# A second contraction pass with 64 of V's columns, issued behind the transposes

## What was changed

The contraction of a unit is cut in two functions. The first pass (high part of `pT`) waits for ACT's copy alone and uses all 128 columns of `vs[:, j, head, :]`. The second pass (low part of `pT`) waits for DVE, uses only the 64 columns of V's high part, and writes partitions 0 to 63 of `O`; the product of the two low parts is no longer in the sum. In most units the unit's four transposes now stand between the two passes, and the scores come behind the second; in the third unit of each group the four transposes of `turn_out` stand between them. The count of matmuls and their moving columns stay as they were.

```diff
-            def contract(b, u):
+            def contract_hi(b, u):
 
                 n, g, j, head = UNITS * b + u, u // NB, u % NB, u // (2 * NB)
                 if g == 0:
                     pe.wait_ge(v_ready, NB * b + j + 1)
                 if j == 0 and some(GROUPS * b + g):
                     pe.wait_ge(o_copied, GROUPS * b + g)
+                pe.wait_ge(p_hi, n + 1)
+                pe.matmul(O[:], vs[:, j, head, :], pT[:, u % PT, 0, :],
+                          start=j == 0, stop=j == NB - 1)
+
+            def contract_lo(b, u):
+
+                n, j, head = UNITS * b + u, u % NB, u // (2 * NB)
                 pe.wait_ge(p_lo, n + 1)
-                for part in range(2):
-                    mm = pe.matmul(O[:], vs[:, j, head, :], pT[:, u % PT, part, :],
-                                   start=(j == 0 and part == 0), stop=(j == NB - 1 and part == 1))
-                mm.then_inc(contracted, 1)
+                pe.matmul(O[:HD, :], vs[:, j, head, :HD], pT[:, u % PT, 1, :],
+                          start=False, stop=j == NB - 1,
+                          skip_group_check=j == NB - 1).then_inc(contracted, 1)
...
                         turn_probs(b, u)
                         score_ahead(b, u, last)
-                        contract(b, u - LAG)
+                        contract_hi(b, u - LAG)
                         if u == LAG and not first:
                             turn_out(b - 1, GROUPS - 1, before(b, u, True, last))
                         if u > LAG:
                             turn_out(b, u // NB - 1, before(b, u, True, last))
+                        contract_lo(b, u - LAG)
                         continue
-                    if u >= LAG:
-                        contract(b, u - LAG)
-                    elif not first:
-                        contract(b - 1, UNITS - LAG + u)
+                    ended = (b, u - LAG) if u >= LAG else (b - 1, UNITS - LAG + u)
+                    if u >= LAG or not first:
+                        contract_hi(*ended)
                     turn_probs(b, u)
+                    if u >= LAG or not first:
+                        contract_lo(*ended)
                     score_ahead(b, u, last)
                     fill(b, u, last)
```

More of the change, by code:

```diff
@@ L605, in _ @@
             for u in range(UNITS - LAG, UNITS):
-                contract(B - 1, u)
+                contract_hi(B - 1, u)
+                contract_lo(B - 1, u)
             turn_out(B - 1, GROUPS - 1, (y_copied, GROUPS * B - 1))
```

## The computation

```python
h = jnp.maximum(_layernorm(x, axis=-1), 0.0)          # x: 16 x 1024 x 512, float32
q = (h @ Wq + bq).reshape(b, n, H, HD)                # H = 8, HD = 64
k = (h @ Wk + bk).reshape(b, n, H, HD)
v = (h @ Wv + bv).reshape(b, n, H, HD)
scores = jnp.einsum('bihd,bjhd->bhij', q, k) / jnp.sqrt(jnp.float32(HD))
mask = jnp.where(adj == 0, jnp.float32(-1000000000.0), jnp.float32(0.0))
weights = jax.nn.softmax(scores + mask[None, None, :, :], axis=-1)
out = jnp.einsum('bhij,bjhd->bihd', weights, v)
x = x + out.reshape(b, n, H * HD)
```

## Baseline

| | us |
|---|---|
| time, median of 3 runs (lowest, highest) | 4194.33 (4191.17, 4195.89) |
| span of the profiled execution | 4186.6 |
| PE busy with matmuls | 4080.4 (97%) |
| PE busy with weight loads (PEld, beside the matmuls) | 3370.6 (81%) |
| DVE busy | 3120.0 (75%) |
| ACT busy | 3149.6 (75%) |
| POOL busy | 1287.4 (31%) |

### Profiler output for the unedited kernel

One profiled execution on the slowest core, in us unless ns is written; L12 is line 12 of the kernel. 1 busy time (PEld: TensorE's weight loads), 2 busy tenths in 40 slices (PEclk: granted clock), 3 DMA queues, 4 the chain that ended last, 5 costly groups with the idle time before them and its releaser, 6 DMA issues.

```text
span 4186.6 us, 77847 instructions
## 1 busy us (share of the span) xinstructions
PE 4080.4 (97%) x22528; PEld 3370.6 (81%) x22528; DVE 3120.0 (75%) x5128; ACT 3149.6 (75%) x5642; POOL 1287.4 (31%) x1665
## 2 busy tenths in 40 slices
PE   7999999999999999999999999999999999999998
PEld 6888888888787887878878788788887888888887
DVE  6877868778687786777867677676777768767677
ACT  5877868778687786867868688686886868868687
POOL 4233332333323333223333233332332322333222
PEclk9999999999999999999999999999999999999999
DMA  5221212212222221122212122121221212212111
GB/s 176 72 73 56 81 48 75 66 57 83 61 60 67 65 77 59 59 67 76 66 59 71 54 76 66 59 79 47 76 72 54 82 48 71 83 44 83 46 51 31
DMA packets 219598, 282.56 MB, mean 67 GB/s; under 512 B 12305, under 2 KB 143377, under 8 KB 210577
## 3 DMA queue, kind: packets, MB, share of 16 engines
q1 hardware_dynamic: 219152, 277.14, 21.9%
HBM read 172.23 MB, written 37.75 MB: 50 GB/s over the span
## 4 chain that ended last, share of the span: by engine, by line
PE 89%; DVE 4%; issue 3%; ACT 2%; DMA 1%; POOL 1%; DVEq 0%; SPq 0%; POOLq 0%; ACTq 0%
PE O L538 21%; PE T L525 19%; PE misc L483 17%; PE S L513 10%; PE S L514 10%; PE misc L496 8%; PE misc L546 3%; DVE pT L796 2%; PE misc L462 1%; ACT pT L633 1%; DVE qA L772 1%; DMA xln<-in_x 1%; ACT qA L664 1%; DVE S L790 1%; DVE hT L762 0%
## 5 line engine op out<-in xcount | busy, mean ns | idle before, releaser
L796 DVE TENSOR_TENSOR pT<-T,pT 128x512 fp32r<-128x512 f32 x2048 | 1412.4, 690 | 831.1 <-ACT pT L633 808.8
L633 ACT CAST pT<-T 128x512 fp32r<-128x512 f32 x2048 | 1192.7, 589 | 711.0 <-PE T L525 676.1
L538 PE MATMUL O<-pT,vs 128*128 128x512 f32 x4096 | 1366.0, 415 | 60.0 <-DVE pT L796 46.0
L790 DVE CUSTOM_DVE_ANT_0 S<-S,mask 128x1024 f32<-128x1024 f32 x1024 | 1252.3, 1223 | 5.9 <-PE S L514 4.3
L525 PEld LDWEIGHTS T<-ident,probs 128*128 128x128 f32 x8192 | 1013.9, 140 | 258.4 <-ACT probs L641 0.3
L525 PE MATMUL T<-ident,probs 128*128 128x128 f32 x8192 | 1210.1, 272 | 0.0
L641 ACT ACTIVATE probs<-S,negmax 128x1024 f32<-128x1024 f32 x1024 | 1152.6, 1126 | 8.5 <-DVE negmax L790 5.3
L538 PEld LDWEIGHTS O<-pT,vs 128*128 128x128 f32 x4096 | 690.9, 189 | 178.2 <-DVE pT L796 70.4
L483 PE MATMUL misc<-hT,wqk 128*128 128x512 f32 x3036 | 789.1, 395 | 0.0
L483 PEld LDWEIGHTS misc<-hT,wqk 128*128 128x128 f32 x3036 | 560.6, 188 | 120.3
L400 POOL TENSOR_TENSOR yparts<-yparts 128x256 f32<-128x256 f32 x256 | 188.7, 737 | 1043.9 <-ACT yparts L624 1043.2
(11 more groups left out here) (68 smaller groups left out, 3333.0 us busy)
## 6 DMA issues: line engine op xcount, KB each, us to landing
wqk<-wqk_split SPq DMA_DIRECT2D x63, 1024.0 KB, 7.0
xln<-in_x SPq DMA_DIRECT2D x240, 256.0 KB, 3.7
xres<-in_x SPq DMA_DIRECT2D x66, 512.0 KB, 3.7
kA<-kA SPq DMA_DIRECT2D x128, 256.0 KB, 3.2
kB<-kB SPq DMA_DIRECT2D x128, 256.0 KB, 3.7
out<-xres SPq DMA_DIRECT2D x64, 512.0 KB, 3.2
probs<-in_adj SPq DMA_DIRECT2D x4, 1024.0 KB, 5.1
wqk_split<-vs SPq DMA_DIRECT2D x3, 1024.0 KB, 11.0
```

Source lines behind the costliest of these rows:

```text
L538: mm = pe.matmul(O[:], vs[:, j, head, :], pT[:, u % PT, part, :], start=(j == 0 and part == 0), stop=(j == NB - 1 and part == 1))
L633: act.copy(pT[:, u % PT, 0, :], T[:, u % 2, :]).then_inc(p_hi, 1)
L790: dve.tensor_tensor_reduce(S[:, s % 2, :], S[:, s % 2, :], mask[:, s % NB, :], 1.0, 3.0e38, ALU.add, ALU.min, negmax[:, s % RING:s % RING ...
L796: dve.tensor_tensor(pT[:, u % PT, 1, :], T[:, u % 2, :], pT[:, u % PT, 0, :].bitcast(F32), ALU.subtract).then_inc(p_lo, 1)
```

## A guess before measuring

The prediction took PE to bound the kernel almost everywhere, with 89% of the span on it. From 4194 us it took 113 and 20 us and added 35 us, giving 4096 us, range 4065 to 4170 us.

## Measured

| | before | after |
|---|---|---|
| time, median (lowest to highest) | 4192.75 us (4188.92 to 4195.89, 4 runs) | 4173.14 us (4172.77 to 4173.93, 4 runs) |
| span of the profiled execution | 4186.6 us | 4170.7 us |

A forecast was written before the change was run, and what follows sets the result against it.

The forecast's parts named there:

- The shorter weight load: At the second pass behind the transposes: loading 64 columns, not 128, saves 0.055 us in each of 2048 units, 113 us.
- Relief from waits on DVE: At PE's waits on DVE: the second transposed operand is needed 0.67 us later, taking back perhaps half of 46.0 us, 20 us.
- The cost on ACT and DVE: ACT's copy of O starts 0.44 us later, 256 times, and quicker PE meets nearly full DVE and ACT: 35 us lost.
- The strongest way to slower: Load no shorter; 64/128-column switches or extra waits open 0.03 us per unit, 61 us: 4255 us; slower by over 0.2%: 0.09.

## Review

### Why the forecast had the direction right and the size wrong

The forecast was 4096 us (98 us faster); the kernel took 4173.14 us (20 us faster, ratio 0.9954, interval 0.9940 to 0.9968).

**What bounds the kernel: right.** PE is busy for 97% of the span before and 98% after, though the chain that ended last runs over PE for 89% before and for 82% after.

**The shorter weight load, forecast at 113 us: wrong, it gave nothing in the new order.** This step failed. The forecast expected a transpose of 128 columns to need 0.057 us, from the pace of matmuls with 512 columns (0.23 us), and took the 0.11 us in which transposes follow as the mark of an exposed weight load. But the 512-column matmuls have float32r operands and the transposes float32, and the pace of one did not carry over to the other. With three of four transposes loading 64 columns in place of 128 (the other 64 rows of their result left unwritten), four transposes still took 0.44 us and the kernel 4170.0 us. With three of four streaming 64 columns, and using 64 rows of the array in place of 128, they followed in 0.06 us. So it is not the columns of the loads that pace the transposes. That their own streams do fits both kernels but is not shown by itself, since rows and streamed columns were halved together. Under the last transpose, 0.109 us long, a full float32r load is covered: with 128 columns too the next load starts 0.11 us later. Cutting that load by 52 ns, as the records show, cut something already hidden. The direct evidence is the new order with the full 128-column load put back: 4172.1 us, for 4173.1 us with 64 columns. That the shorter load would have paid where exposed was shown in the kernel with the 64-row transposes, where the change of array rows held up the second pass: it took 4413.4 us with the 64-column load and 4496.3 us with the full one.

**Relief from waits on DVE, forecast at 20 us: near in size, half right in its reason; it is the main cause of the outcome.** The first pass needs only ACT's high copy and now runs while DVE still writes the low part. With that edit alone (the first pass waits for the high part, the order stays, full loads), the kernel took 4175.5 us, 17 of the 20 us. Three times in each of the 16 graphs DVE has a split of q to do ahead of the low part, and PE waits for it there twice, two units apart. The idle time at these 48 places (two waits each) fell from 67.5 to 56.3 us with that edit alone, 0.23 us or one matmul each time, and to 52.9 us in the changed kernel. The forecast gave the second operand 0.67 us more; but the transposes that now stand between the passes wait for the same low part, since they write the bank of T that it is read from. What counts is therefore the first pass, 0.23 us a place, and 0.07 us more from the transposes having run earlier. In the waits by the profile, PE's idle time on DVE's low part fell from 46.0 to 33.9 us, 12 us where the forecast had said 20. That 20 us is also what the medians differ by is in part luck: the traces show 14.6 us of relief, and about 5 us of the 20 lie elsewhere.

**The cost on ACT and DVE, forecast at 35 us: not seen.** ACT did wait longer for the sum in O before its copy, 204.3 us in place of 72.2 us, as was forecast (0.5 us more in each of 256 groups). PE waited for that copy only 0.7 us in all, before and after, so the delay fell into ACT's slack. And with PE no quicker, DVE and ACT never had to follow a faster PE.

**The strongest way to slower: did not occur.** Going from 128 to 64 columns of the array cost nothing that shows: the matmul behind the transposes takes 0.23 us with either load. Nor did the new waits open a gap in each unit: the first transpose of a unit waited for DVE 96 times in 2048 units, 33.9 us in all, and the second pass once.

The sum was off because its largest term was zero: without the 113 us, and with the 35 us that only a faster PE would have brought left out, it is 4194 - 20 = 4174 us, beside the 4173.14 us measured.

Two things stay open. The short load in the old order took 4185.75 us (ratio 0.9987, interval 0.9978 to 0.9996), 6.6 us under the kernel before, with the same waits and the same pace. These few us do not appear in the new order, where the short and the full load take the same time. And of the 17 us that the earlier first pass gave alone, the trace shows 11.2 us as relief; the rest is of the same size as these 6.6 us.

### What to carry to other kernels

In this kernel a weight load cost only what was not covered ahead of it. So before pricing a shorter load, look whether the load behind it starts sooner, not whether its own record is shorter; and do not take the pace of one operand type from matmuls of another. Where a product has a part that is ready early and one that is ready late, let each pass wait for its own part: here one matmul of 0.23 us moved into a wait gave most of the gain. To see how far a wait can be relieved, ask what the next instruction waits for: here the transposes behind the first pass needed the same event, through the reuse of their bank.

### What the runs showed of the hardware

- A transpose with 128 streamed float32 columns follows the last in 0.109 us, whether it loads 128 or 64 columns; a float32r matmul with four times as many streamed columns follows in 0.23 us.
- A weight load of 64 float32r columns has a record of 137 ns and one of 128 columns one of 189 ns; for the float32 transposes it is 111 and 140 ns. In the kernels with 64-row transposes the load behind a float32r load started 0.05 us after one of 64 columns and 0.11 us after one of 128.
- Going between 128 and 64 rows of the array in each unit opened idle time ahead of the 64-row loads (about 0.28 us in a unit, 568 us in all) and took the kernel from 4173 to 4413 us, though three of four transposes streamed half as much. Going between 128 and 64 columns cost nothing: the kernel took 4173.1 us with it and 4172.1 us without. On a change of tiling mode the Trainium skill, page "TensorEngine Tiling (Array Packing)", section "Key Properties", says that it drains the engine. For rows the trace is in line with it (about 0.28 us idle ahead of the 64-row loads). For columns it shows no such gap: a matmul of 64 columns between two of 128 follows, and is followed, in 0.23 us.
